# A new order of the same steps on four engines in the first stage of an eight-layer kernel

**Trace summary.** One profiled execution on the slowest core, in us unless ns is written; L12 is line 12 of the kernel. 1 busy time (PEld: TensorE's weight loads), 2 busy tenths in 40 slices (PEclk: granted clock), 3 DMA queues, 4 the chain that ended last, 5 costly groups with the idle time before them and its releaser, 6 DMA issues. The chain is left out here.

```text
span 3068.5 us, 78311 instructions
## 1 busy us (share of the span) xinstructions
PE 2755.7 (90%) x28313; PEld 1958.0 (64%) x28313; DVE 2595.8 (85%) x6995; ACT 2420.2 (79%) x6105; POOL 1027.2 (33%) x1693
## 2 busy tenths in 40 slices
PE   6999999999999669979999997976799999999997
PEld 4666666666666446657777775332667777777776
DVE  5899999999999426459999995798499999999996
ACT  3899989999999435547777774498499999999995
POOL 1344444444444200035555552000034444444441
PEclk8999999999999679989999997998899999999998
DMA  1012121111111021101111110000300000000000
GB/s 49 27 34 62 51 38 34 35 34 35 34 34 33 14 61 43 42 21 35 34 34 34 34 35 25 12 0 0 105 9 16 16 16 16 16 16 16 16 16 9
DMA packets 177630, 91.15 MB, mean 30 GB/s; under 512 B 46339, under 2 KB 174021, under 8 KB 177251
## 3 DMA queue, kind: packets, MB, share of 16 engines
q1 hardware_dynamic: 171716, 76.85, 9.3%
q0 software_dynamic: 4096, 8.40, 0.8%
q10 hardware_dynamic: 1440, 0.90, 0.1%
HBM read 43.73 MB, written 42.36 MB: 28 GB/s over the span
## 5 line engine op out<-in xcount | busy, mean ns | idle before, releaser
L2336 DVE TENSOR_TENSOR th<-tf 128x2048 f32<-128x2048 f32 (+1 forms) x256 | 574.1, 2243 | 6.6 <-ACT cg L2139 6.6
L2168 ACT ACTIVATE th<-th 128x2048 f32<-128x2048 f32 (+1 forms) x256 | 481.6, 1883 | 0.6 <-DVE th L2336 0.6
L652 ACT ACTIVATE probf<-probf,colf 128x128 f32<-128x128 f32 x1024 | 313.2, 393 | 0.0
L2116 POOL TENSOR_SCALAR colf<-colf 128x1 f32<-128x1 f32 x64 | 134.8, 2107 | 441.0 <-DVE colf L2317 441.0
L2230 PE MATMUL p_rho<-th,late_w_row 128*32 128x128 f32 x8064 | 277.5, 276 | 2.5 <-ACT th L2168 2.3
L2230 PEld LDWEIGHTS p_rho<-th,late_w_row 128*32 128x32 f32 x8064 | 209.3, 110 | 26.7 <-ACT th L2168 3.6
L1765 PE MATMUL acc<-xnT_all,wT 128*128 128x512 f32 x384 | 181.3, 625 | 29.6 <-DVE tmax L1957 13.2
L2179 ACT ACTIVATE tl<-tf 128x128 f32<-128x128 f32 x640 | 199.6, 391 | 0.0
L656 ACT COPY probTf<-fp 128x1024 f32<-128x1024 f32 x128 | 129.5, 1012 | 45.7 <-PE fp L800 45.7
L800 PE MATMUL fp<-ident,probf 128*128 128x128 f32 x1024 | 142.4, 284 | 23.6 <-ACT ygf L659 20.5
L747 PE MATMUL xp<-ident,prob 128*77 128x128 f32 x1024 | 142.3, 283 | 20.8 <-DVE colc L993 19.4
(11 more groups left out here) (437 smaller groups left out, 8543.1 us busy)
## 6 DMA issues: line engine op xcount, KB each, us to landing
rows<-zeros SPq DMA_DIRECT2D x64, 256.0 KB, 2.4
cxT<-in_ctxT SPq DMA_DIRECT2D x128, 38.5 KB, 1.9
xb<-rows SPq DMA_DIRECT2D x67, 64.0 KB, 1.8
rows<-yb SPq DMA_DIRECT2D x67, 64.0 KB, 1.5
x<-in_x SPq DMA_DIRECT2D x64, 64.0 KB, 1.8
x_mid<-x SPq DMA_DIRECT2D x64, 64.0 KB, 1.5
z<-x_mid SPq DMA_DIRECT2D x64, 64.0 KB
x_next<-z SPq DMA_DIRECT2D x64, 64.0 KB, 1.5
```

Source lines behind the costliest of these rows:

```text
L652: last = nc.scalar.activation(scores, scores, ACT.Exp, bias=colf[s][:, 16 + HALF * hf + h:17 + HALF * hf + h])
L2168: nc.scalar.activation(b, b, ACT.Tanh).then_inc(act_done, ACT_L.did(f"t{c}.tanh", e))
L2336: nc.vector.tensor_tensor(th[i % NT][:, 0:shape[1], :], tf[s][:, CHUNK[n]:CHUNK[n + 1]].unsqueeze(2).to_broadcast(shape), tf[s][:, FEAT:FE ...
```

**Timings so far.**

| | before |
|---|---|
| median of 3 executions | 3070.26 us (3068.97 to 3070.45) |
| the profiled execution | 3070.26 us, span 3068.5 us |
| TensorE matmul busy (PE) | 2755.7 us, 90% |
| VectorE busy (DVE) | 2595.8 us, 85% |
| ScalarE busy (ACT) | 2420.2 us, 79% |
| GpSimd busy (POOL) | 1027.2 us, 33% |

**Computes.**

```python
x = x + _L0_xattn_ref(_layernorm(x), ctx, ctx, key_mask, Wq, Wk, Wv, Wo, rel_emb)   # x: 64 x 128 x 128, ctx: 64 x 77 x 128
x = x + _L0_ffn_ref(_layernorm(x), ...)
...
    # _L0_xattn_ref: 16 heads of 8, 77 keys
    scores = jnp.einsum('bhqd,bhkd->bhqk', qh, kh) / math.sqrt(D_HEAD)
    scores = scores + bias.transpose(2, 0, 1)[None]
    scores = jnp.where(key_padding_mask, scores, -1000000000.0)
    attn = jax.nn.softmax(scores, axis=-1)
    out = jnp.einsum('bhqk,bhkd->bhqd', attn, vh)
    out = out.transpose(0, 2, 1, 3).reshape(Bq, Lq, D_MODEL)
    return out @ Wo.T
...
    # _L0_ffn_ref: 16 heads of 8, 128 keys, causal, rotary q and k
    x = x + _attn(x, ln1_w, ln1_b, conv_w, attn_w, proj_w, n_head)
    x = x + _moe(x, ln2_w, ln2_b, router_w, expert_wv, expert_proj)
```

**Patch.** The four strings of the first stage are replaced. Every engine still does the same steps with the same operands, waits and buffers; the order in a turn and the turn in which a step of a given sequence falls differ. All offsets of a string may move by one together with the point at which the string begins, which alone would change nothing; what changes is the neighbours of a step. Nothing else in the program is different.

```diff
--- before.py
+++ after.py
@@ -141,21 +141,21 @@
 ROUTE_BEHIND = 2
 RANK_BEHIND = 2
 PE_A = """
-    fc.rank@6 x0.o@2 f0.o@5 x0.T x0a.PT@1 f0a.S@3 x0.qkv fc.T@5 x0a.PV@1 f0a.PT@4 f0b.S@3 x0a.S x0b.PT@1 f0a.PV@4
-    x0b.S f0b.PT@4 x0b.PV@1 f0.T@2 fc.route@5 f0b.PV@4 x0.ygT@1 f0.ygT@4 f0.qkv@2 x0.yT@1 f0.yT@4
+    f0.ygT@5 f0.qkv@3 x0.yT@2 f0.yT@5 fc.rank@6 x0.o@2 x0.T f0.o@5 x0.qkv x0a.PT@1 f0a.S@3 fc.T@5 x0a.S f0a.PT@4
+    f0b.S@3 x0a.PV@1 x0b.S f0a.PV@4 x0b.PT@1 f0b.PT@4 f0.T@2 fc.route@5 x0b.PV@1 f0b.PV@4 x0.ygT@1
 """
 ACT_A = """
-    f0.yT@5 f0a.exp@4 f0.v@3 x0.xT x0a.PTc@1 fc.xT@5 x0.v x0b.exp@1 x0a.yg@1 f0a.PTc@4 f0b.exp@4 f0a.yg@4 x0b.PTc@1
-    f0b.PTc@4 f0.xT@2 x0b.yg@1 f0b.yg@4 x0a.exp x0.yT@1
+    x0a.PTc@2 fc.xT@6 f0b.exp@5 f0a.PTc@5 x0a.yg@2 x0b.exp@2 f0a.yg@5 x0b.PTc@2 f0b.PTc@5 f0.xT@3 x0b.yg@2 f0b.yg@5
+    x0a.exp@1 x0.yT@2 f0.yT@5 f0.v@3 x0.xT f0a.exp@4 x0.v
 """
 DVE_A = """
-    f0a.max@4 x0a.add@1 f0.h@3 f0b.add@4 f0.norm@3 x0a.max@1 x0b.add@1 x0b.max@1 fc.max@6 fc.eq@6 f0.conv2@3
-    f0.conv1@3 x0.stats f0.conv0@3 x0.aggr fc.first@6 f0.rden@5 fc.pick@6 x0.rden@2 f0.y@5 x0.y@2 fc.taken@6 x0.norm
-    f0.rope@3 f0.qk@3 x0.x@2 fc.slot@6 f0.x@5 f0.stats@2 fc.stats@5 fc.slot_i@6 f0.aggr@2 fc.aggr@5 x0b.less@1
-    fc.norm@5 f0a.add@3 x0.kT x0.qT f0b.max@4
+    f0.conv1@4 x0.aggr@1 f0.conv0@4 fc.first@7 x0.rden@3 f0.rden@6 fc.pick@7 x0.y@3 f0.y@6 fc.taken@7 x0.norm@1
+    f0.rope@4 f0.qk@4 f0.x@6 x0.x@3 fc.stats@6 fc.slot@7 x0.kT@1 fc.aggr@6 x0b.max@2 fc.slot_i@7 fc.norm@6 x0.qT@1
+    f0a.add@4 f0.stats@3 f0.aggr@3 x0a.add@1 f0a.max@4 x0b.less@2 f0.h@3 f0b.add@4 x0b.add@1 f0.norm@3 f0b.max@4
+    fc.max@6 x0a.max@1 fc.eq@6 f0.conv2@3 x0.stats
 """
 POOL_A = """
-    fc.eps@6 fc.rstd@6 fc.scatter@7 x0.kblk@1 fc.z@6 f0.eps@3 f0.rstd@3 x0.eps x0.rstd f0.kblk@3
+    fc.rstd@6 x0.kblk@1 fc.scatter@7 f0.eps@3 fc.z@6 f0.rstd@3 x0.eps x0.rstd f0.kblk@3 fc.eps@5
 """
 ACT_B = """
     b.y@4 b.hT@3 b.tanh@1 b.xT
```

**Outcome.** New time over old: 1.0108, so slower.

The changed kernel takes 3101.86 us (median of four, 3098.70 to 3110.01) against 3069.61 us of the kernel before (one execution more than above, median of four): the ratio is 1.0108, 95% interval 1.0095 to 1.0122. That is 32 us slower, and the interval lies clear of 1.

A forecast was written before the change was run, and what follows sets the result against it. With TensorE, VectorE and ScalarE nearly full, only gaps of 0.9 to 1.4 us a turn could shrink; ScalarE about level and VectorE level to -0.3 us gave -0.15 us a turn, x 64 = -10 us: 3060 us, range 3025 to 3100.

The forecast's parts named there:

- the work and its durations stay: First stage, every engine: busy work per turn is unchanged, so only idle gaps of 0.9 to 1.4 us a turn can shrink.
- -0.58 - 0.53 + 0.75 + 0.3: ScalarE, us a turn: router-transpose and transposed-probability waits go; a gap at the x0b transposes and a wait before the early copy come.
- level to -0.3 us: VectorE, per turn: perhaps 0.2 us saved at the router's column, against a possible 0.3 us wait for the later self-attention output.
- VectorE's saving: VectorE's 0.77 us wait for the router's column from GpSimd: a 0.8 us maximum replaces a same-size subtraction there, perhaps 0.2 us saved.
- The strongest case for slower: Exposed x0b transposes stall ScalarE and, behind it, TensorE every turn: +0.4 us a turn, 3096 us; slower by over 0.2%: chance 0.36.
- The new gap: ScalarE has only a 0.35 us copy to do before the copy needing the 1.10 us x0b transposes: about 0.75 us gap.
- the level sum: ScalarE about level and VectorE about level to -0.3 us, taken together as -0.15 us a turn.
- The early copy of the transposed input: ScalarE's copy, starting 1.67 us after its transpose ended, moves ahead of an exponential and gives its chain slack.

**Why the prediction was wrong.**

**The outcome.** 3060 us was forecast, faster, with a range up to 3100; the changed kernel takes 3101.86 us, 32 us slower. A turn of the first stage grew from 15.30 to 15.82 us, and over 63 turns of it that is 31.8 us.

**The main cause.** The turn is set by one closed loop of steps over four engines, and the new order puts two costs into that loop which the old one kept off it. One is the collision of the router's normalization on VectorE with the building of the cross-attention's block keys on GpSimd, which start within 0.1 us of each other; the normalization takes 0.71 instead of 0.40 us. The other is on TensorE, which now works without a gap from the router's transpose to the second transposes of the self-attention; the second transposes of the cross-attention stand directly ahead of these. With the block keys built from 8 keys instead of 77 the kernel took 3085.71 us and the turn 15.56; with the second cross-attention transposes halved it took 3086.23 us and the turn 15.61; with both, 3073.56 us and 15.40. The old order with both cuts took 3068.16 us at an unchanged 15.30, so the work of these steps costs only where the new order puts them. The two cuts give back 0.42 of the 0.52 us; the other 0.10 us stays open.

How much of the second cost is the place of those transposes is not shown. In the same unbroken run of TensorE stand the scores of the first cross-attention half. In the old order they ran beside the scores of the second self-attention half (starts 0.06 us apart), and now they run alone. TensorE's busy time went from 14.49 to 14.97 us a turn with the same instructions, and no run restored this overlap.

**The step that failed: "the work and its durations stay".** From this the prediction took that only the idle gaps of each engine count. It added up the waits that go and come on each (ScalarE: -0.58 - 0.53 + 0.75 + 0.3, about level; VectorE: level to -0.3 us) and read the turn from the sum. On every engine a turn is busy time plus idle time, so such a sum gives the turn only if the busy time stays. It grew on all three. TensorE's went from 14.49 to 14.97 us. On VectorE the idle time was level as forecast, 1.12 us a turn before and 1.11 after, and the busy time grew from 14.18 to 14.71 us: that is the whole growth of the turn. 0.31 us of it is the normalization beside GpSimd. The rest is in small pieces: for instance, the copy of the keys used to start 0.08 us before the step ahead of it had ended, and now starts after a wait. On ScalarE the waits that the profile lists were nearly level too, 1.27 and 1.37 us a turn, but all idle time together went from 1.36 to 1.59 us and the busy time from 13.94 to 14.23.

**The path that was not followed.** Each engine was counted alone, and the loop through all of them was not followed, so the prediction could not see which waits have slack. That VectorE does not set the pace by its own work was measured: one maximum halved, about 0.5 us less in each turn, left the new order's turn at 15.83 us and took 0.05 us off the old one's. In the new order the freed time became idle time. A step inside the loop counts: the normalization lost 0.36 us by the cut of the block keys, and the turn 0.26.

**VectorE's saving.** The prediction let a maximum stand in the wait for GpSimd's result, the column of the router's normalization, and took 0.2 us as saved. The wait fell by more, from 0.77 to 0.26 us, and nothing was gained: the normalization starts 3.74 us behind the rotation of q and k, the VectorE step from which a turn is counted here, and it started 3.75 us behind it before. VectorE now waits 0.26 us for the cross-attention keys and about 0.2 us for the self-attention output ahead of the router's variance, so the variance starts 2.58 us behind the rotation instead of 2.14. The old order had the variance earlier but a slower step behind it: GpSimd's addition of epsilon took 0.68 us beside VectorE's shift of the scores by their maximum (two operands in SBUF), and 0.22 us in the new order. What made this stretch longer, 4.45 us from the rotation to the end of the normalization instead of 4.15, is the normalization's own 0.31 us. This alone was taken out by experiment; what the two waits for TensorE cost was not tried.

The collision can be read from the diff. The old GpSimd order had another step between the reciprocal root that the normalization waits for and the block keys; the new one has the block keys directly behind it, so that one event lets both start.

The Trainium skill, "SBUF — State Buffer", section "Who interferes with whom", has VectorE's tensor_scalar among the operations that can take the port pair shared with GpSimd, in which case the second to start waits for the first to finish, and has a VectorE instruction with two SBUF inputs contend with a GpSimd one that reads SBUF. By that rule, the trace agrees in both orders: the normalization started 0.07 us after the 0.70 us block-key product and ended 0.08 us after it, and fell to 0.35 us when that product was cut; the epsilon step took 0.68 us beside that two-input shift, ending 0.08 us after it, and 0.22 us away from it.

**The exposed transposes.** The strongest case for slower named them: a stall of ScalarE that nothing absorbs, +0.4 us a turn, 3096 us. Of this the place was right and the size partly. The new gap was foreseen at 0.75 us and is 0.63 us, and the wait ahead of the copy before it grew from 0.17 to 0.37 us, which was not foreseen. When the transposes are halved, the turn is 0.21 us shorter, and the transposes behind them then wait for the copy of the self-attention output. The prediction gave this case less weight than the level sum, and didn't see that it and the collision lie in one loop and add. That its 3096 us comes near the measured time is in part luck: the collision, which it didn't have, is about half of the loss.

**The early copy of the transposed input.** The copy moved as foreseen: it starts 0.04 us instead of 1.67 us after its transpose. The prediction took this as slack gained, and the stretch of the loop that holds it became no shorter. What the copy is worth by itself was not tried, since no run moved it alone. It makes the keys ready earlier, though, and the block keys are built from them: that GpSimd can start on these beside the normalization needs early keys as well as the new GpSimd order. In the old order the block keys started 5.52 us behind the rotation, after a wait for the keys; in the new one 3.67 us.

**What to carry to other kernels.**

Where several engines are over 90% busy in a fixed order, follow one turn back from a step to its own last start, through whatever released each step, and compare that loop stretch by stretch. The sum of waits on an engine gives the turn only if its busy time stays, so compare busy time and idle time of one turn, not the list of waits. Then test the loop by cutting one step in it and one outside it, in both orders. Here 0.5 us of VectorE work a turn outside it gave nothing in the new order and 0.05 us in the old, and two cuts inside it gave 28 us in the new order. Look at which steps ran beside each other on TensorE, since a new order can end that, and at which VectorE and GpSimd steps a new order releases by one event, for here one of them took 0.71 instead of 0.40 us beside the other.

**What the runs showed of the hardware.**

A 128x128 fp32 tensor_scalar from SBUF to SBUF on VectorE took 0.71 us when a 128x308 product on GpSimd was in progress, 0.40 us in the old order and 0.35 us with the product cut to 128x32. The reverse was there too: a 128x1 operation on GpSimd took 0.68 us during a 128x616 tensor_tensor on VectorE, and 0.22 us where that ran elsewhere. The first was tested by cutting the product; the second was only seen in the traces. Lists of waits show neither; the duration of the single instruction does.

Two groups of TensorE matmuls on 32 rows each took less time side by side. Apart, 1.06 us (609.92 to 610.98) and 0.85 us (608.05 to 608.90) passed until the next step on TensorE started. Next to each other in the order they started at 510.93 and 510.99 us, and the next step at 511.98, so both took 1.05 us together. Summed durations of the instructions don't show this; the start times do.
